# A conditional residual layer on one core: the condition's weights applied to x before the signed products instead of in a second stage

## The chip, the cores and the metric

The kernel runs on one core of a Trainium2 chip. The metric is the device time of one execution in microseconds (us), with each input in memory as the reference has it. Stretches and clocks come from one profiled execution.

## The reference

The batch has 32 samples of 32 rows of 512 numbers. Each sample has a coefficient, a 512x512 mask of zeros and ones (int32, 1 MB a sample, 32 MB in all) and a condition from 0 to 15 that picks one of sixteen 32x32 matrices.

```python
def _L0_cond_ref(hidden_states, W, b, coeff, mask):
    output = jnp.einsum('bsi,oi->bso', hidden_states, W) + b
    sign = (2 * mask - 1).astype(hidden_states.dtype)
    diff = jnp.einsum('bsi,bio->bso', hidden_states, sign)
    return output + diff * coeff[:, None, None]

def _L1_cond_ref(x, weights, condition):
    W = weights[condition]
    return jnp.einsum('bct,bcd->bdt', x, W)
x = x + _L0_cond_ref(x, L0_cond_W, L0_cond_b, condB_coeff, mask_Bx4096x4096_ik1)
x = x + _L1_cond_ref(x, L1_cond_weights, itok_B_0_15)
```

The second line mixes the 32 rows of a sample with each other, the first works along the 512 columns.

## The kernel before

Samples are taken in groups of four (`BG`), eight groups (`G`); four samples of 32 rows fill the 128 partitions. The 512 input columns are split in four blocks `t`, column 4a + t in partition a of block t. All is float32. A matmul of float32 shows as two records on TensorE, a transpose as one.

At the start TensorE turns W into `wT` (L342, with the identity added, so that x itself is in the product) and x into `xT` (L363, in two halves; x's halves lie in the last two slots of `sgn` until then). The gather (L432) picks every sample's 32x32 matrix by a matmul with a table of ones, VectorE turns it (`turn_weights`, L293) into `w2`, GpSimd adds the identity (L177, `w2r`).

Each mask lands in one of eight slots of `raw`. VectorE's `convert` (L275) makes it `sgn` = 2c times mask minus c, also in eight slots. `sample(g, j)` (L394) is TensorE's first stage: `linear` (L384), four matmuls of 32 columns, one for each block and each into its own quarter of the partitions of `acc[j]`, and `signed` (L389), four more into the same quarters. Four matmuls of 32 columns lie in four column groups of the array. ScalarE's `evacuate` (L203) copies `acc[j]` into `x1`. `second_stage(g)` (L409) contracts the 128 partitions, so quarters and rows at once, with `w2r`: one matmul a sample into `mix[g % 2]`. VectorE's `finish` (L299) adds the bias times the column sums of the weights (L456) and writes `y`. The order of each engine's program is written out: the second stage of a group stands behind the first sample of the next group, and VectorE finishes a group behind conversions of a later one, for which it doesn't wait on that finish.

SyncE's queue (L136) issues W, half of x, three masks, the other half of x, and then each mask as soon as the conversion eight masks earlier is done. The last two masks come in six pieces (`PIECES`, L43), of which ScalarE converts three. The stores of all groups stand behind the last piece. The last group has a written-out end (L469 to L497): its last sample in halves and three stores, of 192 KB and two of 32 KB.

All conversions wait for the first stage of eight masks earlier (`acc_done`) alone. Semaphores that the text names: `mask_landed` and `piece_landed` (transfers), `signs` (conversions), `mix_done` (second stage), `y_ready` (finish).

## Time and profile before

| | |
|---|---|
| runs (3) | median 99.9 us, 99.67 to 99.93 |
| profiled execution | 99.79 us, its span 98.0 us |
| granted TensorE clock | 0.999 |
| busy | TensorE matmuls 82.3 us (84%), VectorE 56.7 (58%), ScalarE 27.3 (28%), GpSimd 4.0 (4%) |
| queue of SyncE | 38.77 MB, 96.4% of 16 DMA engines' span |
| memory | read 36.77 MB, written 2.10 MB |

The span goes from the first to the last instruction, and an execution's time lies around it. Busy times of TensorE come from pipelined matmuls, so they say that it works, not that it works at its peak. The chain of waits is followed back from the last instruction, at each step to what released it.

### The profile page before, as it was taken

The page shows a single profiled execution, that of the slowest core. Times are in us where ns is not written, and L with a number is a line of the kernel's source. Part 1 is how long each engine was busy: PE and PEld are TensorE (multiplying, and loading weights), DVE is VectorE, ACT ScalarE, POOL GpSimd, SP SyncE. Part 2 cuts the span into 40 slices and gives each one's busy share as a digit, 9 for nine tenths or more (in the row PEclk, how much of TensorE's full clock was granted, in tenths as well). Part 3 has the DMA queues.
Part 4 walks back from the last instruction along what each step waited for, and adds up shares of the span by engine and source line. Part 5 has one row for each costly group of instructions (what it writes and reads, how often), then busy time and mean ns, then how long its engine had stood idle before and what let it go on. Part 6 is the DMA issues. An engine that isn't in the chain of part 4 may idle for free.

```text
span 98.0 us, 1604 instructions
## 1 busy us (share of the span) xinstructions
PE 82.3 (84%) x678; PEld 30.2 (31%) x678; DVE 56.7 (58%) x62; ACT 27.3 (28%) x44; POOL 4.0 (4%) x8
## 2 busy tenths in 40 slices
PE   0069969999999999999998798779877987799960
PEld 0068952212833272323331131112111221123410
DVE  5022379429298508976556655675557555853860
ACT  0502241302623311222422222222222222227720
POOL 3000000003900000000000000000000000000000
PEclk9999999999999999999999999999999999999999
DMA  1999999999999999999999999999999999999974
GB/s 33 391 406 425 425 421 421 421 415 421 411 428 428 421 425 421 408 425 421 415 425 428 415 421 421 421 421 411 415 418 428 425 421 421 411 400 390 395 300 130
DMA packets 6876, 38.96 MB, mean 398 GB/s; under 512 B 805, under 2 KB 1125, under 8 KB 2646
## 3 DMA queue, kind: packets, MB, share of 16 engines
q1 hardware_dynamic: 6784, 38.77, 96.4%
q8 instruction: 5, 0.08, 0.3%
q10 hardware_dynamic: 86, 0.10, 0.3%
q14 instruction: 1, 0.01, 0.0%
HBM read 36.77 MB, written 2.10 MB: 397 GB/s over the span
## 4 chain that ended last, share of the span: by engine, by line
DMA 59%; PE 29%; DVE 8%; issue 1%; DVEq 1%
DMA raw<-in_mask_Bx4096x_ik_dram 54%; PE acc L391 7%; DVE sgn L282 6%; PE acc L386 5%; DMA x<-in_L_cond_W_dram 5%; PE gat L433 4%; PE acc L350 2%; PE acc L347 2%; PE mix L365 2%; PE mix L406 2%; PE acc L365 1%; PE acc L348 1%; DVE y L300 1%; PE mix L423 1%; PE gat L365 1%
## 5 line engine op out<-in xcount | busy, mean ns | idle before, releaser
L282 DVE TENSOR_SCALAR sgn<-raw,twice_c,minus_c 128x2048 f32<-128x2048 int32 x30 | 39.7, 1342 | 18.6 <-DMA raw<-in_mask_Bx4096x_ik_dram 18.6
L391 PE MATMUL acc<-sgn,xT 128*32 128x512 f32 (+1 forms) x256 | 33.6, 590 | 5.7 <-DVE sgn L282 5.7
L386 PE MATMUL acc<-wT,xT 128*32 128x512 f32 (+1 forms) x256 | 32.8, 586 | 0.9 <-DVE xT L270 0.9
L209 ACT ACTIVATE x<-acc 128x512 f32<-128x512 f32 x31 | 18.5, 598 | 51.3 <-PE acc L391 51.2
L391 PEld LDWEIGHTS acc<-sgn,xT 128*32 128x32 f32 x256 | 7.1, 109 | 28.3 <-DVE sgn L282 19.4
L386 PEld LDWEIGHTS acc<-wT,xT 128*32 128x32 f32 x256 | 8.0, 110 | 20.1 <-issue 20.0
L406 PE MATMUL mix<-x,w2r 128*32 128x512 f32 x62 | 8.4, 594 | 0.0
L347 PE MATMUL acc<-ident,x 128*128 128x128 f32 x8 | 2.7, 429 | 5.9 <-DMA x<-in_L_cond_W_dram 5.9
L300 DVE SCALAR_TENSOR_TENSOR y<-bias_all,w2r,mix 128x512 f32<-128x512 f32 (+1 forms) x8 | 5.9, 743 | 1.9 <-PE mix L406 1.9
L177 POOL TENSOR_TENSOR w2r<-w,ident_c 128x1024 f32<-128x1024 f32 x1 | 3.2, 3212 | 22.0 <-DVE w L295 22.0
L347 PEld LDWEIGHTS acc<-ident,x 128*128 128x128 f32 x8 | 2.2, 323 | 5.8 <-issue 5.8
L295 DVE STREAM_TRANSPOSE w<-gat 128x512 f32<-128x512 f32 x2 | 2.0, 1050 | 3.1 <-PE gat L433 3.1
L433 PE MATMUL gat<-x,onehot 128*128 128x512 f32 x4 | 3.7, 1054 | 0.0
L257 DVE COPY wT<-acc 128x512 f32<-128x512 f32 x2 | 1.4, 692 | 3.7 <-PE acc L350 2.2
L290 DVE TENSOR_SCALAR sgn<-raw,twice_c,minus_c 128x512 f32<-128x512 int32 (+2 forms) x4 | 2.3, 581 | 1.9 <-DMA raw<-in_mask_Bx4096x_ik_dram 1.7
L216 ACT ACTIVATE sgn<-raw,minus_c,twice_c 128x1024 f32<-128x1024 int32 (+2 forms) x3 | 2.7, 885 | 1.5 <-DMA raw<-in_mask_Bx4096x_ik_dram 1.5
L406 PEld LDWEIGHTS mix<-x,w2r 128*32 128x32 f32 x62 | 1.9, 109 | 3.6 <-issue 3.6
L192 ACT ACTIVATE wT<-acc 128x512 f32<-128x512 f32 x2 | 1.2, 597 | 6.3 <-PE acc L350 6.3
L350 PE MATMUL acc<-ident,x 128*128 128x128 f32 x12 | 2.8, 360 | 0.0
L246 DVE TENSOR_SCALAR wrap<-cond_row 1x32 f32<-1x32 int32 x1 | 0.2, 170 | 4.0 <-DMA bias_row<-in_L_cond_b_dram 4.0
L350 PEld LDWEIGHTS acc<-ident,x 128*128 128x128 f32 x12 | 2.2, 218 | 0.1
L456 PEld LDWEIGHTS gat<-ones,w2r 32*128 32x128 f32 x16 | 1.9, 186 | 0.8 <-issue 0.8
(47 smaller groups left out, 33.7 us busy)
## 6 DMA issues: line engine op xcount, KB each, us to landing
raw<-in_mask_Bx4096x_ik_dram SPq DMA_DIRECT2D x30, 1024.0 KB, 18.5
sgn<-in_x_dram SPq DMA_DIRECT2D x2, 1024.0 KB, 11.1
out_dram<-y SPq DMA_DIRECT2D x7, 256.0 KB, 9.0
raw<-in_mask_Bx4096x_ik_dram SPq DMA_DIRECT2D x3, 512.0 KB, 17.4
x<-in_L_cond_W_dram SPq DMA_DIRECT2D x1, 1024.0 KB, 5.0
raw<-in_mask_Bx4096x_ik_dram SPq DMA_DIRECT2D x1, 256.0 KB, 17.6
raw<-in_mask_Bx4096x_ik_dram SPq DMA_DIRECT2D x2, 128.0 KB, 17.4
out_dram<-y SPq DMA_DIRECT2D x1, 192.0 KB, 2.1
```

What stands on the lines that cost most here:

```text
L177: nc.gpsimd.tensor_tensor(w2r[:, :, 0:BG * C].rearrange("p g (b d) -> p g b d", b=BG), w2[:, :, :].rearrange("p (g b) d -> p g b d", b=BG) ...
L209: nc.scalar.activation(x1[:, b % SLOTS, :], acc[j][:, :], ACT.Copy).then_inc(x1_ready, 1)
L216: nc.scalar.activation(sgn[:, BG + j, lo:hi], raw[:, BG + j, lo:hi], ACT.Identity, bias=minus_c[:, b:b + 1], scale=twice_c[:, b:b + 1]).th ...
L282: nc.vector.tensor_scalar(sgn[:, b % SLOTS, :], raw[:, b % SLOTS, :], twice_c[:, b:b + 1], minus_c[:, b:b + 1], ALU.mult, ALU.add).then_in ...
L300: nc.vector.scalar_tensor_tensor(y[p0:p1, g, lo:hi], bias_all[p0:p1, lo:hi], w2r[p0:p1, g, BG * C:BG * C + 1], bank, ALU.mult, ALU.add).th ...
L347: nc.tensor.matmul(to, block_w, ident[:, :], start=True, stop=False)
L350: last = nc.tensor.transpose(to, block_w, ident[:, :])
L365: last = nc.tensor.transpose(xtr[n][t][:, :].rearrange("p (i r) -> p r i", r=T)[:, r, :], x_in[:, n, D * r:D * r + D].rearrange("p (a t) - ...
L386: nc.tensor.matmul(bank[S * t:S * t + S, 0:w], x_of(g, j, t), wT[:, D * t + lo:D * t + lo + w], start=True, stop=False)
L391: return nc.tensor.matmul(bank[S * t:S * t + S, 0:w], x_of(g, j, t), sgn[:, slot, D * t + lo:D * t + lo + w], start=False, stop=True)
L406: return nc.tensor.matmul(bank[S * j:S * j + S, 0:w], w2r[:, g, C * j:C * j + C], x1[:, (BG * g + j) % SLOTS, lo:lo + w], start=True, stop ...
L433: last = nc.tensor.matmul(gat[n][:, :], onehot[:, :, :].rearrange("n t b -> n (t b)"), cw.rearrange("n (c d) -> n d c", c=C)[:, n * NCOND: ...
```

## The change

The second stage goes. For a group, `weigh` multiplies the four samples of x, as they lie in memory (rows of the four samples in the 128 partitions), with the group's `w2`: 128x128, zero outside the four 32x32 blocks on the diagonal, which the gather now makes by sending the other blocks' conditions out of range (`other`). One matmul of 128 columns for each block `t` turns x and mixes its rows. ScalarE copies the result into `xw_now` (`xw_last` for the last group). Then `linear` is four matmuls of 128x512, accumulated over t in one bank, and `signed` sixteen matmuls of 32x512, four blocks times four samples, each sample in its quarter of the partitions, into the same bank `mix`. `finish` reads it as before, with the column sums in `few`. The identity for W comes as `ones_w`, which GpSimd makes in `y` (2048 columns) and VectorE adds while it copies `wT`; the one for the weights is added on the diagonal of `cw`.

`sgn` keeps eight slots, but the first seven groups use the first four and the last group the other four; `raw` still has eight. VectorE waits for `mix_done` before it finishes a group and before it converts for the next. x comes whole ahead of mask 0, in rows of 2 KB. The last two masks come in five pieces, ScalarE converts one, and every group has one store of 256 KB. The arrays `x_in`, `w_in` and `cw` have room of their own. ScalarE has lost all evacuations.

```diff
-    HALF = D // 2
+    HALF = G // 2
+    PIECES = [(2, 0, 2), (3, 0, 2), (2, 2, 4), (3, 2, 3), (3, 3, 4)]
     GAP = P // NCOND
-    PIECES = [(2, 0, 2 * D), (2, 2 * D, 4 * D),
-              (3, 0, 2 * D), (3, 2 * D, 3 * D), (3, 3 * D, 3 * D + HALF), (3, 3 * D + HALF, 4 * D)]
-    assert S == C == 32 and T == BG == 4 and G % 2 == 0 and B * S == 2 * T * P and 2 * NCOND == C
-    x_v = x.rearrange("b s d -> (b s) d").rearrange("(n p r) d -> n p (r d)", n=2, r=T)
+    assert S == C == 32 and T == BG == 4 and G % 2 == 0 and 2 * NCOND == C
+    x_v = x.rearrange("b s d -> (b s) d").rearrange("(n g p) d -> n p g d", n=2, p=P)
...
         sgn = sb("sgn", [P, SLOTS, T * D])
-        x_in = sgn[:, SLOTS - 2:SLOTS, :]
-        xT = sb("xT", [P, T, B * S])
-        x1 = sb("x1", [P, SLOTS, D])
...
-        w2r = sb("w2r", [P, G, BG * C + 1])
+        xw_now = sb("xw_now", [P, T, P])
+        xw_last = sb("xw_last", [P, T, P])
...
+        xw_ps = gat[:, 0, :]
+        mix = gat[:, 1, :]
+        xw_last_ps = acc[:, 0, :]
+        mix_last = acc[:, 1, :]
...
+            def slot_free(b):
+                was = b - SLOTS
+                if was >= 0 and was % BG == BG - 1:
+                    sp.wait_ge(group_ready, was // BG + 1)
+                elif was >= 0:
+                    sp.wait_ge(signs, (BG - 1) * (was // BG) + was % BG + 1)
+            sp.dma_start(w_in[:, :, :], w_v).then_inc(w_landed, 16)
+            for n in range(2):
+                sp.dma_start(x_in[:, HALF * n:HALF * n + HALF, :], x_v[n, :, :, :]).then_inc(x_landed[n], 16)
+            for b in range(B - 2):
+                slot_free(b)
...
+            slot_free(B - 2)
+            slot_free(B - 1)
+            for n, (j, t0, t1) in enumerate(PIECES):
+                lo, hi = D * t0, D * t1
+                sp.dma_start(raw[:, BG + j, lo:hi], mask_v[BG * LAST + j, :, lo:hi]).then_inc(piece_landed[n], 16)
+            for g in range(G):
                 sp.wait_ge(y_ready, g + 1)
                 sp.dma_start(out_v[g, :, :], y[:, g, :]).then_inc(stored, 16)
...
+            nc.gpsimd.memset(cw[:, :], 0.0).then_inc(cw_zero, 1)
...
+            nc.gpsimd.memset(ones_w, 0.0).then_inc(ones_w_zero, 1)
+            pool.wait_ge(ones_w_zero, 1)
+            nc.gpsimd.affine_select(out=ones_w, in_=ones_w, compare_op=ALU.not_equal, fill=1.0,
+                                    base=0, pattern=[[1, T], [-1, D]], channel_multiplier=T)\
+                .then_inc(ones_w_ready, 1)
+            pool.wait_ge(cw_landed, 16)
+            nc.gpsimd.tensor_scalar(cw[:, 0:C * C:C + 1], cw[:, 0:C * C:C + 1], 1.0, None, ALU.add)\
+                .then_inc(cw_ready, 1)
...
+                act.wait_ge(xw_done, g + 1)
+                nc.scalar.activation(xw_now[:, :, :], xw_ps.rearrange("p (t n) -> p t n", t=T), ACT.Copy)\
+                    .then_inc(xw_ready, 1)
+            copy_xw(0)
+            act.wait_ge(xw_last_done, 1)
+            nc.scalar.activation(xw_last[:, :, :], xw_last_ps.rearrange("p (t n) -> p t n", t=T), ACT.Copy)\
+                .then_inc(xw_last_ready, 1)
+            for g in range(1, LAST):
+                copy_xw(g)
```

```diff
+                dve.wait_ge(ready, count)
+                nc.vector.tensor_tensor(wT[:, t:t + 2, :], acc[:, t:t + 2, :],
+                                        ones_w[:, t:t + 2, :], ALU.add)\
+                    .then_inc(wT_ready, 1)
...
+                nc.vector.scalar_tensor_tensor(y[:, g, :], bias_all[:, :], few[:, g:g + 1], bank,
+                                               ALU.mult, ALU.add).then_inc(y_ready, 1)
+            for b in range(B - BG):
+                if b % BG == 0 and b > 0:
+                    dve.wait_ge(mix_done, b // BG)
+                    finish(b // BG - 1, mix)
                 dve.wait_ge(mask_landed[b % SLOTS], 16 * (b // SLOTS) + 16)
-                if b >= SLOTS:
...
+                convert(b, b % BG, 0, T).then_inc(group_ready if b % BG == BG - 1 else signs, 1)
+                if b == 0:
+                    dve.wait_ge(gather_done, 1)
+                    nc.vector.transpose(w2[:, :, :].rearrange("p b d -> p d b"),
+                                        gat[:, :, :].rearrange("p n (d c) -> p (n d) c", c=C)).then_inc(w2_turned, 1)
+            dve.wait_ge(mask_landed[BG], 16 * (LAST // 2) + 16)
+            convert(B - 4, BG, 0, T)
+            dve.wait_ge(mix_done, LAST)
+            finish(LAST - 1, mix)
+            dve.wait_ge(mask_landed[BG + 1], 16 * (LAST // 2) + 16)
+            convert(B - 3, BG + 1, 0, T)
+            for n, (j, t0, t1) in enumerate(PIECES):
+                if n != 1:
+                    dve.wait_ge(piece_landed[n], 16)
+                    convert(BG * LAST + j, BG + j, t0, t1).then_inc(signs_last, 1)
             dve.wait_ge(mix_done, G)
...
+            finish(LAST, mix_last)
```

TensorE's program, mostly new lines:

```diff
+            pe.wait_ge(ones_w_ready, 1)
+            pe.wait_ge(w_landed, 16)
...
+                    last = nc.tensor.transpose(acc[:, t, :].rearrange("p (a q) -> p q a", q=T)[:, q, :],
+                                               w_in[:, q, :].rearrange("p (a t) -> p t a", t=T)[:, t, :],
+                                               ident[:, :])
                 last.then_inc(wT_done, 1)
...
             pe.wait_ge(row_ready, 1)
...
+            nc.tensor.matmul(few[:, 0:T * B + B], ones[0:1, :], row[:, :], start=True, stop=True).then_inc(bc_done, 1)
+            nc.tensor.matmul(bia[:, :], ones[0:1, :], bias_row[:, :], start=True, stop=True).then_inc(bias_done, 1)
             pe.wait_ge(onehot_ready, 1)
-            pe.wait_ge(cw_landed, 16)
+            pe.wait_ge(cw_ready, 1)
...
+            def weigh(to, x_g, w_g):
+                for t in range(T):
+                    last = nc.tensor.matmul(to[:, P * t:P * t + P], x_g.rearrange("p (a t) -> p t a", t=T)[:, t, :],
+                                            w_g, start=True, stop=True)
+                return last
+            def linear(bank, xw):
+                for t in range(T):
+                    nc.tensor.matmul(bank, xw[:, t, :], wT[:, t, :], start=t == 0, stop=False)
+            def signed(bank, xw, slot, j, t):
+                return nc.tensor.matmul(bank[S * j:S * j + S, :], xw[:, t, S * j:S * j + S],
+                                        sgn[:, slot + j, D * t:D * t + D], start=False, stop=t == T - 1)
+            pe.wait_ge(x_landed[0], 16)
             pe.wait_ge(x_landed[1], 16)
...
+            pe.wait_ge(wT_ready, 2)
+            pe.wait_ge(w2_turned, 1)
+            weigh(xw_ps, x_in[:, 0, :], w2[:, 0:BG, :].rearrange("p b d -> p (b d)")).then_inc(xw_done, 1)
+            weigh(xw_last_ps, x_in[:, LAST, :], w2[:, BG * LAST:B, :].rearrange("p b d -> p (b d)"))\
+                .then_inc(xw_last_done, 1)
...
+                nc.tensor.matmul(few[:, g:g + 1], w2[:, BG * g:BG * g + BG, :].rearrange("p b d -> p (b d)"),
+                                 ones[:, 0:1], start=True, stop=True)
+            pe.wait_ge(xw_ready, 1)
+            linear(mix, xw_now)
+            pe.wait_ge(xw_last_ready, 1)
+            linear(mix_last, xw_last)
+            for g in range(LAST - 1):
+                pe.wait_ge(group_ready, g + 1)
+                for t in range(T):
+                    for j in range(BG):
+                        last = signed(mix, xw_now, 0, j, t)
+                last.then_inc(mix_done, 1)
+                weigh(xw_ps, x_in[:, g + 1, :],
+                      w2[:, BG * g + BG:BG * g + 2 * BG, :].rearrange("p b d -> p (b d)")).then_inc(xw_done, 1)
+                pe.wait_ge(xw_ready, g + 2)
+                pe.wait_ge(y_ready, g + 1)
+                linear(mix, xw_now)
+            pe.wait_ge(group_ready, LAST)
+            for t in range(T):
+                for j in range(BG):
+                    last = signed(mix, xw_now, 0, j, t)
+            last.then_inc(mix_done, 1)
```

```diff
+            pe.wait_ge(signs_last, 1)
+            for t in range(2):
+                for j in range(BG - 1):
+                    signed(mix_last, xw_last, BG, j, t)
             pe.wait_ge(signs_act, 1)
...
+                for j in range(2):
+                    signed(mix_last, xw_last, BG, j, t + 2)
+                signed(mix_last, xw_last, BG, 3, t)
+            pe.wait_ge(signs_last, 3)
+            for j in range(2, BG):
+                signed(mix_last, xw_last, BG, j, 2)
+            pe.wait_ge(signs_last, 4)
+            for j in range(2, BG):
+                last = signed(mix_last, xw_last, BG, j, 3)
             last.then_inc(mix_done, 1)
```

The same on the engines' programs, as they are compiled; L numbers are those of each kernel. First the start, GpSimd before (`ident` is the identity, `w` the turned weights) and now:

```order
L167 MEMSET ident 128x128
L169 ISA [waits ident_zero]
L169 AFFINE_SELECT ident<-ident 128x128
L171 IOTA kq 128x1
L177 TENSOR_TENSOR w2r<-w,ident_c 128x8x128 [waits w2_turned,table_step]
```

```order
L171 IOTA kq 128x1
L173 MEMSET ident 128x128
L175 AFFINE_SELECT ident<-ident 128x128 [waits ident_zero]
L177 MEMSET cw 128x1024
L179 MEMSET other 1x128
L181 AFFINE_SELECT other<-other 1x128 [waits other_full]
L184 MEMSET ones 128x128
L186 MEMSET factors 128x32 x2
L188 MEMSET y 128x2048
L190 AFFINE_SELECT y<-y 128x2048 [waits ones_w_zero]
L195 TENSOR_SCALAR cw<-cw 128x32 [waits cw_landed]
```

Behind `ident` stand nine instructions more, the two longest on 2048 columns of `y`, which is `ones_w`; TensorE's first transpose waits for the last but one. TensorE in the start, before up to its first signed matmul, and now:

```order
L350 MATMUL acc<-ident,x 128x128 x4
L347 MATMUL acc<-ident,x 128x128
L348 MATMUL acc<-ident 128x128
L365 MATMUL mix<-ident,sgn 128x128 x4
L365 MATMUL acc<-ident,sgn 128x128 x12
L386 MATMUL acc<-wT,xT 32x512 x4
L423 MATMUL mix<-bias_row,ones 128x512
L391 MATMUL acc<-sgn,xT 32x512 x4
L433 MATMUL gat<-x,onehot 128x512 x2
```

```order
L295 MATMUL acc<-ident,w_in 128x128 x16
L300 MATMUL few<-row,ones 128x160
L302 MATMUL bia<-bias_row,ones 128x512
L307 MATMUL gat<-cw,onehot 128x512 x2
L315 MATMUL gat<-w,x_in 128x128 x4
L315 MATMUL acc<-w,x_in 128x128 x4
L336 MATMUL few<-ones,w 128x1 x8
L321 MATMUL gat<-wT,xw_now 128x512 x4
L321 MATMUL acc<-wT,xw_last 128x512 x4
L324 MATMUL gat<-sgn,xw_now 32x512 x16
```

Between the gather (now L307) and the first signed matmul (now L324) stand two weighings, eight column sums and two linear parts; before, the first signed matmul stood ahead of the gather. Second, one group of the middle, VectorE before and now:

```order
L282 TENSOR_SCALAR sgn<-raw,twice_c,minus_c 128x2048 [waits acc_done,mask_landed4]
L282 TENSOR_SCALAR sgn<-raw,twice_c,minus_c 128x2048 [waits acc_done,mask_landed5]
L282 TENSOR_SCALAR sgn<-raw,twice_c,minus_c 128x2048 [waits acc_done,mask_landed6]
L282 TENSOR_SCALAR sgn<-raw,twice_c,minus_c 128x2048 [waits acc_done,mask_landed7]
L300 SCALAR_TENSOR_TENSOR y<-bias_all,w2r,mix 128x512 [waits mix_done]
```

```order
L261 SCALAR_TENSOR_TENSOR y<-bias_all,few,gat 128x512 [waits mix_done]
L256 TENSOR_SCALAR sgn<-raw,coeffs 128x2048 [waits mask_landed0]
L256 TENSOR_SCALAR sgn<-raw,coeffs 128x2048 [waits mask_landed1]
L256 TENSOR_SCALAR sgn<-raw,coeffs 128x2048 [waits mask_landed2]
L256 TENSOR_SCALAR sgn<-raw,coeffs 128x2048 [waits mask_landed3]
```

The finish stood behind the four conversions of a later group, and stands now ahead of them, at the `mix_done` of the group just before, which the conversions' slots need too. TensorE there, before (a sample and the second stage) and now:

```order
L386 MATMUL acc<-wT,xT 32x512 [waits x1_ready]
L386 MATMUL acc<-wT,xT 32x512 x3
L391 MATMUL acc<-sgn,xT 32x512 [waits signs]
L391 MATMUL acc<-sgn,xT 32x512 x3
L406 MATMUL mix<-x,w2r 32x512 [waits y_ready,x1_ready]
L406 MATMUL mix<-x,w2r 32x512 x3
```

```order
L324 MATMUL gat<-sgn,xw_now 32x512 [waits group_ready]
L324 MATMUL gat<-sgn,xw_now 32x512 x15
L315 MATMUL gat<-w,x_in 128x128 x4
L321 MATMUL gat<-wT,xw_now 128x512 [waits y_ready,xw_ready]
L321 MATMUL gat<-wT,xw_now 128x512 x3
```

One sample's wait for `signs` and its eight matmuls were repeated four times; now one wait for `group_ready` stands ahead of all sixteen signed matmuls, and the next group's linear part behind them. Third, the end of TensorE's program, before and now:

```order
L391 MATMUL acc<-sgn,xT 32x512 [waits signs_act]
L391 MATMUL acc<-sgn,xT 32x512
L391 MATMUL acc<-sgn,xT 32x512 [waits signs]
L391 MATMUL acc<-sgn,xT 32x512
L391 MATMUL acc<-sgn,xT 32x256 [waits signs,signs_act]
L391 MATMUL acc<-sgn,xT 32x256 x2
L391 MATMUL gat<-sgn,xT 32x256 x3
L391 MATMUL acc<-sgn,xT 32x256 [waits signs_act]
L391 MATMUL gat<-sgn,xT 32x256 [waits signs]
L406 MATMUL mix<-x,w2r 32x512 [waits y_ready,x1_ready]
L406 MATMUL mix<-x,w2r 32x512 x2
L406 MATMUL acc<-x,w2r 32x256 [waits x1_ready] x2
```

```order
L324 MATMUL acc<-sgn,xw_last 32x512 [waits signs_last]
L324 MATMUL acc<-sgn,xw_last 32x512 x5
L324 MATMUL acc<-sgn,xw_last 32x512 [waits signs_act]
L324 MATMUL acc<-sgn,xw_last 32x512 x5
L324 MATMUL acc<-sgn,xw_last 32x512 [waits signs_last]
L324 MATMUL acc<-sgn,xw_last 32x512
L324 MATMUL acc<-sgn,xw_last 32x512 [waits signs_last]
L324 MATMUL acc<-sgn,xw_last 32x512
```

L324's x5 behind the wait for `signs_act` are the third block of samples 0 and 1, then the first of sample 3, then the fourth of 0 and 1, then the second of 3; the last four are the third and fourth blocks of samples 2 and 3.

## Rows read from the trace of the kernel before

**Rows 1.** The page, memory traffic in 40 slices of the span, GB/s
```profile
GB/s 33 391 406 425 425 421 421 421 415 421 411 428 428 421 425 421 408 425 421 415 425 428 415 421 421 421 421 411 415 418 428 425 421 421 411 400 390 395 300 130
```

**Rows 2.** The chain of waits in order of time: start us, us, what
```profile
46.11 18.48 DMA raw<-in_mask_Bx4096x_ik_dram
...
84.49 1.36 DVE sgn L282
...
85.89 1.07 PE acc L391 x8
...
95.37 0.41 DVE y L300
```

**Rows 3.** Timeline of VectorE: start us, us, engine line op out<-in [idle before]
```profile
32.31 1.35 DVE L282 TENSOR_SCALAR sgn<-raw,twice_c,minus_c 128x2048 f32<-128x2048 int32 x1 [0.74 <-DMA raw<-in_mask_Bx4096x_ik_dram]
...
37.12 0.75 DVE L300 SCALAR_TENSOR_TENSOR y<-bias_all,w2r,mix 128x512 f32<-128x512 f32 x1 [0.96 <-PE mix L406]
37.78 3.86 DVE L282 TENSOR_SCALAR sgn<-raw,twice_c,minus_c 128x2048 f32<-128x2048 int32 x3
...
82.01 1.35 DVE L282 TENSOR_SCALAR sgn<-raw,twice_c,minus_c 128x2048 f32<-128x2048 int32 x1 [1.14 <-DMA raw<-in_mask_Bx4096x_ik_dram]
83.27 0.74 DVE L300 SCALAR_TENSOR_TENSOR y<-bias_all,w2r,mix 128x512 f32<-128x512 f32 x1
```

**Rows 4.** Timeline of TensorE's matmuls in the middle
```profile
43.63 1.04 PE L391 MATMUL acc<-sgn,xT 128*32 128x512 f32 x8
...
44.49 1.04 PE L386 MATMUL acc<-wT,xT 128*32 128x512 f32 x8
```

**Rows 5.** Stretch, length, busy PE PEld DVE ACT POOL, PEclk, DMA share, GB/s
```profile
57.00:67.00 10.00, 8.41 (x80) 2.10 (x76) 6.04 (x5) 2.39 (x4) 0.00 (x0) 1.00 1.01 419
```

**Rows 6.** The chain of waits at the start
```profile
0.74 4.99 DMA x<-in_L_cond_W_dram
...
6.67 0.43 PE acc L348 x2
...
10.49 0.22 PE acc L348 x2
...
15.72 1.05 PE mix L423 x2
...
17.77 3.62 PE gat L433 x4
```

**Rows 7.** Timeline of GpSimd
```profile
0.73 0.20 POOL L167 MEMSET ident<- 128x128 f32 x1 [0.29 <-POOLq L509]
1.17 0.29 POOL L169 TENSOR_SCALAR_AFFINE_SELECT ident<-ident 128x128 f32<-128x128 f32 x1 [0.23 <-POOL ident L167]
...
23.54 3.21 POOL L177 TENSOR_TENSOR w2r<-w,ident_c 128x1024 f32<-128x1024 f32 x1 [21.99 <-DVE w L295]
```

**Rows 8.** Timeline of the start: a copy, the transpose of the weights, the column sums
```profile
12.38 0.60 ACT L196 ACTIVATE xT<-mix 128x512 f32<-128x512 f32 x1 [0.92 <-PE mix L365]
...
21.42 1.97 DVE L295 STREAM_TRANSPOSE w<-gat 128x512 f32<-128x512 f32 x2 [3.15 <-PE gat L433]
...
34.01 1.94 PE L456 MATMUL gat<-ones,w2r 32*128 32x1 f32 x16
```

**Rows 9.** Timeline of TensorE at the end
```profile
92.74 0.38 PE L391 MATMUL acc<-sgn,xT 128*32 128x256 f32 x1
92.78 0.55 PE L391 MATMUL gat<-sgn,xT 128*32 128x256 f32 x4
```

**Rows 10.** Timeline of the end: pieces converted by ScalarE and VectorE
```profile
88.26 1.24 ACT L216 ACTIVATE sgn<-raw,minus_c,twice_c 128x1024 f32<-128x1024 int32 x1 [0.64 <-DMA raw<-in_mask_Bx4096x_ik_dram]
...
89.54 0.81 DVE L290 TENSOR_SCALAR sgn<-raw,twice_c,minus_c 128x1024 f32<-128x1024 int32 x1 [1.21 <-DMA raw<-in_mask_Bx4096x_ik_dram]
```

**Rows 11.** DMA issues: KB each, us from issue to landing
```profile
out_dram<-y SPq DMA_DIRECT2D x1, 192.0 KB, 2.1
...
out_dram<-y SPq DMA_DIRECT2D x1, 32.0 KB, 1.8
```

More of the change, by code:

```diff
@@ L130, in cond_resid_kernel @@
         stored = sem("stored")
-        last_stored = sem("last_stored")
         block = ctx.enter_context(nc.Block())
@@ L156, in _ @@
[L156 to L163 removed]
+            sp.wait_ge(stored, 16 * G)
         @block.gpsimd
```

370 lines of the change are left out of this document (70 added, 300 removed).

## The prediction

> **What bounds the kernel now.** The page first: the DMA engines move 408 to 428 GB/s from the fourth slice of 40 to the thirty-fifth [rows 1]. The chain of waits agrees: over the middle it is stretches of some 18.5 us of mask transfer with one conversion between them [rows 2]. The timeline of VectorE gives the pace. Mask 7 is in at 32.3 and mask 27 at 82.0 [rows 3]: 20 masks, 2.485 us each, 9.94 us per group of four, so mask b is in at 14.9 + 2.485b, mask 31 at about 91.9. What can be won or lost is what happens after 91.9: the span ends at 98.0. The profiled execution took 99.79 us, 1.8 more than its span, and the median of the runs is 99.9, so a span S stands for S + 1.9. Less than 0.3% (0.3 us) cannot be told from no change.
>
> The engines have slack before: in a stretch of ten microseconds TensorE is busy 8.4 and VectorE 6.0, at a granted clock of 1.00, which is the 2.4 GHz level [rows 5]. They work independently of each other: `sgn` has eight slots.
>
> **The change, part by part.** *The loop over a group.* `sgn` now has four slots for all groups but the last, and VectorE waits for `mix_done` before it converts the next group. So per group, in series: the finish, whose follower starts 0.66 later (37.12 to 37.78); four conversions, 1.26 apart (82.01 to 83.27) and 1.35 for the last [rows 3], 5.1 in all; 0.05 to TensorE (a conversion begins at 84.49 and takes 1.36, TensorE starts at 85.89 [rows 2]); 16 signed matmuls. Four matmuls of 32 columns in four column groups (eight records) follow each other every 0.86 (43.63 to 44.49 [rows 4]) and the last four end 1.07 after their start [rows 2]: 3 x 0.86 + 1.07 = 3.65; 0.05 back. Sum: 0.66 + 5.1 + 0.05 + 3.65 + 0.05 = **9.5 us**, against the 9.94 of the transfers. It keeps up, but gains only 0.44 per group on any lag.
>
> TensorE's other work lies beside VectorE's 5.8 us: four weighing matmuls of 128 columns, eight records of 0.11 (a pair takes 0.22 at 10.49 [rows 6]) and 0.2 of drain, 1.1; ScalarE's copy 0.6 [rows 8] and its two hops 0.1; the linear part, four matmuls of 128x512, 0.86 each by the same rate per column, 3.44. Together 5.3. If that cover went (the linear part at the gather's 1.81 per matmul, 3.62 for two [rows 6]) TensorE would bound; that is a rival below.
>
> *The second stage, the evacuations by ScalarE, x's 32 transposes and the 0.9 us of `L406` per group go.* None ended a wait of the middle, so they are worth nothing there.
>
> *The start.* Here the change costs. TensorE now waits for GpSimd's `ones_w`. From [rows 7]: 128 columns take 0.20 as memset and 0.29 as select; with 0.1 of each fixed, 0.8 and 1.5 ns per column. Then `ident` is done at 1.6, `cw` (1024 columns) takes 0.9, the small tables 1.0, `ones_w` 1.7 to fill, 0.2 wait, 3.1 to select: **8.7**. A faster GpSimd gains at most 3.0, since W isn't in before 5.73 [rows 6]; a slower one costs: at the 3.1 ns per column of the tensor_tensor [rows 7], the select takes 6.4 and all is 3.3 later. I take 8.7, by the rows of the same operations. Then, in TensorE's order: 16 transposes, one record of 0.21 each (a pair takes 0.43 at first [rows 6]), to 12.1; the broadcast 0.5 and the bias 1.05 to 1.7 [rows 6] to 14.0; the gather 3.62 [rows 6] to 17.6. VectorE meanwhile makes `onehot`, two sums of 128x1024 from PSUM (some 1.28 each, 0.74 per 512 [rows 3] less one fixed part) and conversion 0: hidden under the gather, which leaves it about 0.7. Then its transpose of `w2`, 1.97 [rows 8], to 19.7; two weighings 1.95, to 21.7; eight column sums 1.9 [rows 8], to 23.6; **two** linear parts, 6.9, to 30.5, since the last group's stands ahead of the first signed matmul; signed 3.65 with 0.15 of hops: `mix_done` of group 0 at **34.3**. Masks 1 to 3 are converted long before.
>
> *The lag.* Group 6's `mix_done` comes at 34.3 + 6 x 9.5 = **91.3**. With no lag it would be mask 27's landing 82.0 + 1.35 + 0.05 + 3.65 = 87.05. So the lag is 4.2 us at the end; it was 6.9 and had six groups to shrink. For no lag group 0 would have to be done by 30.1.
>
> *Transfers.* The masks' slots are released later: mask 12 needs conversion 4, at 34.3 + 0.66 + 1.35 = 36.3, and is due at 44.7. A transfer alone needs about 2.1 [rows 11] and 2.5 of moving. Not starved; SP's issues and stores follow. x comes in rows of 2 KB and ahead of mask 0: the slices in which 2 KB rows are stored show 390 to 400 GB/s for 421 [rows 1], so 2 MB may put the masks 0.3 later, hidden by the lag; without the lag it would count in full.
>
> *The end.* Conversion 28 is done while VectorE waits for 91.3. Then finish to 92.0, conversion 29 to 93.25, the first piece (0.81 [rows 10]) to 94.05; the other three are done by 95.7 (0.72 apart for 1024 columns, 0.45 for 512). ScalarE's piece (1.24 [rows 10]) has long been ready. From 94.1 TensorE has 16 matmuls, four in each column group. Here the order matters, since it isn't the even order of the middle: three, three, then two and one of column group 3, twice, then two, two. The end of before shows that column groups run past one another: `acc`'s fourth block (its second record at 92.74) runs ahead of `gat` records that stand before it in the program (92.78) [rows 9]. So each column group takes its own 4 x 0.86: 94.1 + 3.44 + 0.2 = **97.75**. Finish 0.8, to 98.55. Before, VectorE's last piece ends at 95.78 [rows 2] and the span 2.22 later with a 32 KB store; a store of 192 KB landed 0.3 later than one of 32 KB [rows 11], so 256 KB costs 2.6: span **101.15**. Gone from the tail are ScalarE's evacuations and the last second stage; they don't pay for the lag. 101.15 + 1.9 = **103.0 us**.
>
> **Rivals.**
> *The column groups run in order.* Then the 16 are six steps of 0.86 (3, 3, 3, 3, 2, 2), 5.2 for 3.44: span 102.9, **104.8 us**. For it: before, nothing had to run past more than six records, here column group 3's first stands behind eight matmuls. Against it: [rows 9]. Chance 0.17. The Trainium skill, "TensorE: Matmul & The Clock Gate" (Part 3: Packing small matmuls), says that matmuls start and end strictly in program order; by that rule this rival would be the forecast. The trace disagrees, by the 0.04 us between 92.74 and 92.78.
>
> *A later start.* The select at 3.1 ns per column (+3.3), or TensorE staying at the rate of its first microseconds, where a pair of records takes 0.43 and not 0.22 [rows 6], through the gather (up to +3.6): either moves 34.3, and the end with it, **106.3 us**. For the second: before, the pair of 0.22 comes at 10.49, 4.8 us after the first record, with true matmuls among the transposes. Chance 0.16. The Trainium skill, same page (Part 4: PE-mode transpose), says that transposes don't engage the fast clock as matmuls do; no row here separates the two.
>
> *TensorE's rate drops in the last group*, after about 2.8 us of idleness (91.3 to 94.1), at the 1.2 GHz level: 3.44 becomes 6.9, **106.4 us**. Before, its longest waits in the middle were under 1 us. Chance 0.05.
>
> *The linear part at the gather's rate*: 7.24 for 3.44, TensorE's loop 3.65 + 1.8 + 7.24 = 12.7 per group, seven times, about **130 us**. Against: a 128x128 pair takes 0.22 with contiguous columns, and only the gather's were strided. Chance 0.03.
>
> *It catches up* (the faster side). If group 0 is done by 30.1, everything is paced by the transfers: the point that decides is whether the start is 4.2 us shorter than I make it, or the loop 0.7 shorter. ScalarE's piece is then ready at 90.8, column group 3 needs four matmuls from there, 94.4, finish 95.2, span 97.4 to 97.8: **99.3 to 99.7 us**. For it: GpSimd's rate is the least sure term, and it could give 3.0 of the 4.2. Chance 0.12, split 0.07 faster and 0.05 the same.
>
> **How the numbers follow.** The forecast has 0.47: 103.0. The range leaves out catching up and the linear rival (0.15): from 101.0, a start 2 us shorter, to 106.6, the late start. Faster 0.07, same 0.05, slower 0.88.
>
> **What would show it.** Right: VectorE's waits change from DMA to `mix_done`; finishes 9.5 apart, the first at 34.3; the last at 91.3 with every mask long landed; TensorE first busy at about 8.7; the transfers still at 420 GB/s to 92 and then idle. Wrong: conversions that wait for masks in the later groups (caught up), finishes more than 9.9 apart (TensorE binds, or the clock fell), gaps in the transfers before 90 (slots released too late), or an end of TensorE more than 3.7 after the first piece (in order).

## The result, and the profile after

The changed kernel took 109.7 us in the median (108.97 to 116.04, 4 runs), the kernel before beside it 99.9. The ratio is 1.096, 95% interval 1.085 to 1.106: slower, as forecast, but by 9.8 us instead of 3.1, and outside the range that was given (101.0 to 106.6). Ratios and intervals here compare fast executions alone, those within 1.5% of the fastest of their kernel; the profiled executions of experiments 1, 3, 5 and 6 are slower ones, so of these only single stretches are read. The profiled execution took 108.97 us, its span is 106.8. Against the forecast span of 101.15 that is 5.65 us to explain.

Two rows of the page after, the granted clock and the rate of the memory, in 40 slices of 2.67 us:

```profile
PEclk9999985589999999999999999999999999996699
...
GB/s 43 375 364 383 435 426 420 420 417 426 423 423 411 423 423 420 423 420 420 426 420 420 423 414 417 426 420 420 423 414 430 414 394 397 406 209 100 0 0 98
```

The transfers still run at some 420 GB/s, fall off near 94 us and leave the last slices almost empty, where in [rows 1] they ran to the end. They no longer bound the kernel. The chain of waits says what does (start us, us, what; the start, two of the groups, and the end):

```profile
5.42 1.93 POOL y L190
...
7.40 3.69 PE acc L295 x16
...
12.77 3.63 PE gat L307 x4
...
16.42 1.90 DVE w L273
...
18.46 2.21 PE gat L315 x8
20.66 1.76 PE acc L315 x8
22.43 1.68 PE few L336 x16
...
31.08 3.57 PE gat L324 x32
34.65 2.08 PE gat L315 x8
...
36.76 0.61 ACT xw_now L211
...
37.41 3.70 PE gat L321 x8
41.11 3.57 PE gat L324 x32
...
91.21 3.62 PE gat L324 x32
94.82 0.02 issue
94.84 0.75 DVE y L261
95.60 1.99 DVE sgn L256 x2
97.59 0.04 issue
97.63 5.95 PE acc L324 x32
103.58 0.02 issue
103.60 0.75 DVE y L261
```

From 31.08 to 94.82 no transfer and no conversion stands in it. A group is signed matmuls 3.57, weighing 2.08, ScalarE's copy 0.61, the linear part 3.70, with hops 10.02 us, six times over; that is TensorE and one wait of TensorE. VectorE, whose side of the loop the forecast made 9.5 us long (with TensorE's signed matmuls in it), waits for TensorE in every group: on the page its idle time ahead of the finishes is 35.9 us, released by the signed matmuls, and ahead of all conversions 1.0 us. The page's groups (line engine op, out<-in, form xcount | busy us, mean ns | idle before):

```profile
L256 DVE TENSOR_SCALAR sgn<-raw,coeffs 128x2048 f32<-128x2048 int32 (+2 forms) x34 | 40.8, 1260 | 1.0 <-DMA raw<-in_mask_Bx4096x_ik_dram 1.0
L321 PE MATMUL gat<-wT,xw_now 128*128 128x512 f32 x56 | 25.9, 605 | 4.1 <-ACT xw_now L211 4.1
...
L261 DVE SCALAR_TENSOR_TENSOR y<-bias_all,few,gat 128x512 f32<-128x512 f32 x7 | 5.3, 752 | 35.9 <-PE gat L324 35.9
L315 PEld LDWEIGHTS gat<-w,x_in 128*128 128x128 f32 x56 | 13.6, 326 | 8.8 <-issue 8.8
L315 PE MATMUL gat<-w,x_in 128*128 128x128 f32 x56 | 15.0, 416 | 2.1 <-DVE w L273 2.1
```

The first end of the signed matmuls is at 34.65 (forecast 34.3), the seventh at 94.83 (91.3), the end of the last 16 matmuls at 103.58 (97.75), and the span ends 2.45 after the last finish. So of the 5.65 us the start has 0.35, the loop 3.2, the end 2.3, and the tail gives 0.2 back.

### The profile page after: what moved, and what is told of

Read it like the earlier page. It is cut to its first block, busy times and chain, and to the rows that moved or that the text cites. A ratio compares the mean times of both kernels' runs of the same rounds, so it can differ in the third digit from the quotient of the medians.

```text
span 106.8 us, 1016 instructions
## 1 busy us (share of the span) xinstructions
PE 87.1 (82%) x424; PEld 41.7 (39%) x424; DVE 52.4 (49%) x50; ACT 7.9 (7%) x11; POOL 6.6 (6%) x16
## 4 chain that ended last, share of the span: by engine, by line
PE 82%; POOL 6%; DVE 5%; ACT 3%; issue 1%; POOLq 0%
PE gat L321 24%; PE gat L324 23%; PE gat L315 14%; PE acc L324 6%; PE acc L295 3%; ACT xw_now L211 3%; PE gat L307 3%; PE acc L321 3%; DVE sgn L256 2%; POOL y L190 2%; DVE w L273 2%; PE acc L315 2%; POOL y L188 2%; PE few L336 2%; DVE y L261 1%
## 5 line engine op out<-in xcount | busy, mean ns | idle before, releaser
L256 DVE TENSOR_SCALAR sgn<-raw,coeffs 128x2048 f32<-128x2048 int32 (+2 forms) x34 | 40.8, 1260 | 1.0 <-DMA raw<-in_mask_Bx4096x_ik_dram 1.0
L321 PE MATMUL gat<-wT,xw_now 128*128 128x512 f32 x56 | 25.9, 605 | 4.1 <-ACT xw_now L211 4.1
L324 PE MATMUL gat<-sgn,xw_now 128*32 128x512 f32 x224 | 25.5, 595 | 0.0
L261 DVE SCALAR_TENSOR_TENSOR y<-bias_all,few,gat 128x512 f32<-128x512 f32 x7 | 5.3, 752 | 35.9 <-PE gat L324 35.9
L315 PEld LDWEIGHTS gat<-w,x_in 128*128 128x128 f32 x56 | 13.6, 326 | 8.8 <-issue 8.8
L315 PE MATMUL gat<-w,x_in 128*128 128x128 f32 x56 | 15.0, 416 | 2.1 <-DVE w L273 2.1
L321 PEld LDWEIGHTS gat<-wT,xw_now 128*128 128x128 f32 x56 | 10.1, 190 | 15.3 <-issue 10.0
L324 PEld LDWEIGHTS gat<-sgn,xw_now 128*32 128x32 f32 x224 | 6.6, 109 | 17.9 <-issue 13.3
L211 ACT ACTIVATE xw_now<-gat 128x512 f32<-128x512 f32 x7 | 4.2, 597 | 68.1 <-PE gat L315 68.1
L324 PE MATMUL acc<-sgn,xw_last 128*32 128x512 f32 x32 | 5.9, 761 | 2.9 <-DVE sgn L256 2.9
L324 PEld LDWEIGHTS acc<-sgn,xw_last 128*32 128x32 f32 x32 | 1.4, 134 | 7.3 <-DVE sgn L256 3.8
L307 PE MATMUL gat<-cw,onehot 128*128 128x512 f32 x4 | 3.7, 1054 | 0.0
L321 PE MATMUL acc<-wT,xw_last 128*128 128x512 f32 x8 | 3.6, 592 | 0.0
L321 PEld LDWEIGHTS acc<-wT,xw_last 128*128 128x128 f32 x8 | 1.5, 190 | 1.9 <-issue 1.9
```

What stands on the lines that cost most here:

```text
L211: nc.scalar.activation(xw_now[:, :, :], xw_ps.rearrange("p (t n) -> p t n", t=T), ACT.Copy)\
L256: return nc.vector.tensor_scalar(sgn[:, slot, lo:hi], raw[:, b % SLOTS, lo:hi], twice_c[:, b:b + 1], minus_c[:, b:b + 1], ALU.mult, ALU.add)
L261: nc.vector.scalar_tensor_tensor(y[:, g, :], bias_all[:, :], few[:, g:g + 1], bank, ALU.mult, ALU.add).then_inc(y_ready, 1)
L307: last = nc.tensor.matmul(gat[:, n, :], onehot[:, :], cw[:, :].rearrange("n (c d) -> n d c", c=C)[:, n * NCOND:n * NCOND + NCOND, :], star ...
L315: last = nc.tensor.matmul(to[:, P * t:P * t + P], x_g.rearrange("p (a t) -> p t a", t=T)[:, t, :], w_g, start=True, stop=True)
L321: nc.tensor.matmul(bank, xw[:, t, :], wT[:, t, :], start=t == 0, stop=False)
```

## The experiments

All kernels but the ninth and the tenth are the changed kernel with the edit shown.

**1. A contiguous operand for the weighing.** ScalarE copies a group of x so that block t's 128 columns lie side by side, ahead of time; the matmuls read the copy.

```diff
+            def copy_x(g, slot):
+                nc.scalar.activation(xc[:, slot, :, :], x_in[:, g, :].rearrange("p (a t) -> p t a", t=T), ACT.Copy)\
+                    .then_inc(xc_ready, 1)
...
-                    last = nc.tensor.matmul(to[:, P * t:P * t + P], x_g.rearrange("p (a t) -> p t a", t=T)[:, t, :],
+                    last = nc.tensor.matmul(to[:, P * t:P * t + P], x_g[:, t, :],
```

> Theory A, that TensorE's own chain sets the pace and that a weighing takes 2.1 us because its stationary operand is read with a stride of four: ScalarE lays x out block by block, a weighing falls to 4 x 0.22 + 0.2 = 1.1 us, TensorE's chain to about 9.05 us, VectorE's loop (9.5) takes over, finishes are 9.5 apart, the first mix_done comes some 2 us earlier (32.7), the seventh at about 89.7, span about 101.7, 103.8 us. Rival B, that a weighing is slow for another reason (two records of 128 columns, the change between 128 and 32 columns, the clock): it stays at 2.1, finishes stay 10.0 apart, span 106 to 107.

Measured: ratio 1.050, interval 1.044 to 1.056; of the changed kernel's 9.6% nearly half is gone, and the spans of its two shortest executions, 101.6 and 102.1 us, lie at the 101.7 that was expected. One group of the profiled execution's chain:

```profile
68.69 0.75 DVE y L274
69.44 5.04 DVE sgn L269 x4
74.48 0.04 issue
74.52 3.69 PE gat L337 x32
...
78.23 0.75 DVE y L274
```

The loop is now 9.54 us, and it is the forecast's own: finish, four conversions, signed matmuls. The weighing has left the chain. (That execution took 111.67 us, its first `mix_done` came at 40.04 instead of near 32.7: matmuls of its start took twice their time, which the last section returns to.) So the sum of 9.5 was right, and it did not hold because TensorE's side was longer than the 9.0 it had been given.

**2. An even order for the last 16 matmuls.** TensorE waits for ScalarE's piece, too, and then takes block after block, four column groups each.

```diff
+            for t in range(T):
+                if t == 2:
+                    pe.wait_ge(signs_last, 3)
+                elif t == 3:
+                    pe.wait_ge(signs_last, 4)
+                for j in range(BG):
+                    last = signed(mix_last, xw_last, BG, j, t)
```

> The last sixteen signed matmuls in four even steps over the column groups. Theory C, that matmuls start in program order: before this edit six steps of 0.86 and a slow stretch made 5.95 us, now four steps, 3.65 and the slow stretch (0.6) and at most 0.3 of waits, 4.2 to 4.5 us, span 105.2. Rival D, that column groups run past each other as I had forecast, and that the clock alone made 3.65 into 5.95: it stays at 5.9, span 106.8.

Measured: ratio 1.090 (1.083 to 1.096), not to be told from 1.096. In the trace the last 16 took 5.21 us for 5.95. That is one step of 0.86 less, near enough, but 1.5 more than four steps. The granted clock says where the 1.5 is (columns: window, PE busy and count, clock, DMA share, GB/s):

```profile
98.00:100.00 2.00, 1.39 (x8) 0.57 0.07 25
100.00:102.00 2.00, 2.00 (x16) 0.57 0.00 0
102.00:104.00 2.00, 1.77 (x20) 1.00 0.00 0
```

**3. TensorE kept busy before the end.** Three linear matmuls into an unused bank stand in the pause after `mix_done`.

```diff
+            for t in range(3):
+                nc.tensor.matmul(acc[:, 2, :], xw_last[:, t, :], wT[:, t, :], start=True, stop=True)
             pe.wait_ge(signs_last, 1)
```

> Three matmuls of 128x512 into an unused bank fill 2.6 of the 2.85 us in which TensorE idles ahead of the last signed matmuls; the granted clock then stays at 1.00 to the end. Theory C (in order, six steps): 5.95 falls to 5.4, span 106.2. Rival D (clock alone): 5.95 falls to 3.7, span 104.5. If the clock has no part in it: 5.95 stays.

Measured: the whole kernel told nothing (107.25 to 113.52, no usable ratio), since the clock fell elsewhere: it read 0.64 and 0.51 from 24 to 28 us, and 0.50 from 70 to 72. The last 16 tell something: started at 100.65, 4.52 us, at a clock of 1.00. So the lower clock cost 1.4 us, and what is left without it is five steps of 0.86 and the 0.2 of drain, neither four nor six. It does not follow that the pause brought the lower clock: the clock had fallen earlier in this execution, and experiments 5 and 7 keep the pause and have the clock at 1.00 behind it.

**4. The finish behind the last pieces.** VectorE finishes the seventh group after it has converted everything, so that TensorE has no pause.

```diff
             for b in range(B - BG):
...
-            dve.wait_ge(mix_done, LAST)
-            finish(LAST - 1, mix)
...
+            dve.wait_ge(mix_done, LAST)
+            finish(LAST - 1, mix)
             dve.wait_ge(mix_done, G)
             finish(LAST, mix_last)
```

> VectorE finishes group 6 behind the last conversions instead of ahead of them. They need no bank and no slot that TensorE holds, so they are done by 92 to 94 and TensorE goes from group 6 to group 7 without its pause of 2.85 us, and at the full clock: the end's 5.95 becomes 5.4 by theory C (3.7 by rival D). Span 106.8 - 2.85 - 0.55 = 103.4 (101.7 by D). A rival for the pause itself, that it was a transfer and not VectorE's order: the pieces land by 92, so nothing of it should stay.

Measured: ratio 1.057 (1.055 to 1.059), span 103.5. The end of its chain:

```profile
92.41 3.57 PE gat L324 x32
95.98 4.32 PE acc L324 x30
```

The last 16 follow the 16 before them without a gap and take 4.49 us in all (4.32 from where the chain takes them up), with a clock of 1.00 in every window from 94 to 102. The 16 ahead of them, in the even order, took 3.57: one step of 0.86 less. It is five steps for the second time, with every piece converted beforehand. The span is 3.3 us shorter with no change to the loop, although the first `mix_done` came 1.2 later (35.86), so the end gave back 4.5: the pause of 2.8 and the rest from the last 16.

**5. An earlier start.** TensorE turns W without waiting for `ones_w`; VectorE waits for it instead.

```diff
-            pe.wait_ge(ones_w_ready, 1)
+            pe.wait_ge(ident_ready, 1)
             pe.wait_ge(w_landed, 16)
...
+            dve.wait_ge(ones_w_ready, 1)
```

> TensorE's first transpose waits for the identity alone and no longer for GpSimd's 2048-column table, so it starts when W is in, at about 5.8 instead of 7.4. If the chain from the first transpose to the end has no slack, as theory A says, everything comes 1.6 us earlier: first mix_done 33.0, span 105.2. Rival: the start is held by the tables, the masks' transfers or the gather's inputs (the weights' copy was ready at 8.6), and less than 0.5 is left of it.

Missed: ratio 1.090 (1.086 to 1.093). TensorE did start earlier, but VectorE's program is in order. The turning of w2 stands behind conversion 0, and that waits for mask 0:

```profile
2.25 12.04 DMA raw<-in_mask_Bx4096x_ik_dram
...
14.32 1.35 DVE sgn L260
15.66 1.81 DVE w L277
...
17.61 2.21 PE gat L320 x8
```

The weighing starts at 17.61 for 18.46, and the clock in this run read half until 29, so that its first `mix_done` came at 37.7. In its last group the pause ahead of the last 16 stands as before, 2.86 us, and the clock is at 1.00 behind it:

```profile
102.36 4.53 PE acc L329 x30
```

The term that the forecast feared most, GpSimd's `ones_w`, has mask 0 right behind it.

**6. Contiguous weighing, eight slots, finishes off the chain.** Edits 1 and 4, with all eight slots of `sgn` used in turn and VectorE finishing a group two conversions into the next.

```diff
-                if b % BG == 0 and b > 0:
+                if b % BG == 2 and b > BG:
                     dve.wait_ge(mix_done, b // BG)
...
-                convert(b, b % BG, 0, T).then_inc(group_ready if b % BG == BG - 1 else signs, 1)
+                convert(b, b % SLOTS, 0, T).then_inc(group_ready if b % BG == BG - 1 else signs, 1)
```

> x laid out contiguously as in e1, sgn in eight slots again, and the finish of a group in the middle of the next group's conversions, the last behind them all. Theory A: neither the weighing nor VectorE's loop binds, TensorE's chain 3.6 + 1.16 + 0.67 + 3.7 = 9.1 us is left and then the transfers (9.94): the signed matmuls start 9.1 apart until the lag is gone (first at about 29 to 36, by the clock at the start), then 9.9; no pause ahead of the last sixteen. Span 97 to 99 where the start is quick. Rival: the four slots were not what made 9.54 in e1 (a signed group starts 0.42 behind the last conversion there), spacing stays 9.5 and span above 101.

Measured: ratio 1.014 (1.006 to 1.022); the two shortest spans, 98.6 and 98.7, lie in the expected range. In the profiled one, whose first `mix_done` came at 39.98, the lag never closed, and TensorE alone makes the loop to the end:

```profile
63.55 3.57 PE gat L336 x32
67.12 1.10 PE gat L327 x8
...
68.24 0.61 ACT xw_now L213
...
68.89 3.70 PE gat L333 x8
72.59 3.57 PE gat L336 x32
```

9.05 us per group, and the weighing is 1.10, the forecast's number to the digit: with a contiguous operand.

**7. No pause at the start.** Two matmuls into an unused bank, after `wT` is ready, cover TensorE's wait for w2.

```diff
+            for t in range(2):
+                nc.tensor.matmul(acc[:, 2, :], ident[:, :], wT[:, t, :], start=True, stop=True)
             pe.wait_ge(w2_turned, 1)
```

> Two idle matmuls of 128x512 into an unused bank in the 2.1 us in which TensorE waits for the turned weights. Theory E, that the clock falls to its lower level because of that pause (granted 0.50 from 16 to 22 us in the changed kernel) and that this is what makes its executions differ by 1 to 7 us: the first mix_done comes at 34 in every profile, the runs lie within 1 us of each other, the median is 108.5. Rival: the fall comes from the gather before it, whose strided operand keeps TensorE at half rate, and the matmuls change nothing.

Missed: ratio 1.110 (1.107 to 1.114), the slowest of all. That the executions would lie within 1 us did come true, 110.62 to 111.26, but they are equally slow: each has a mean granted clock of 0.953. The clock:

```profile
12.00:16.00 4.00, 4.00 (x6) 0.77 1.00 418
16.00:20.00 4.00, 4.00 (x12) 0.80 1.01 422
20.00:24.00 4.00, 4.00 (x27) 1.00 1.01 422
24.00:28.00 4.00, 4.00 (x6) 0.57 1.01 420
```

TensorE is busy in all of it and the clock falls twice, and once more from 80 to 84 (0.69); the linear parts that begin at 23.82 and 78.90 took 5.24 and 5.40 us for 3.54 and 3.70 in the changed kernel's chain. The pause at the start is not what lowers it there. Nor does the pause ahead of the last 16 do it by itself, which this kernel has too (TensorE waits from 94.82 to 97.63 in the changed kernel, here from 97.93 to 100.74): the clock reads 1.00 from 98 on, and the same 16 matmuls in the same order take 1.4 less than the changed kernel's 5.95:

```profile
98.71 1.99 DVE sgn L256 x2
...
100.74 4.53 PE acc L324 x30
```

**8. All of it.** Edits 5, 6 and 7, and ScalarE taking the third piece, the last 16 matmuls in the order in which their pieces are ready.

```diff
-                if n != 1:
+                if n != 2:
...
+            for ready, of in [(1, [(0, 0), (0, 1)]), (2, [(0, 2), (1, 0), (0, 3), (1, 1)]),
+                              (3, [(1, 2), (2, 0), (1, 3), (2, 1)]), (4, [(3, 0), (3, 1)]), (5, [(3, 2)]),
+                              (0, [(2, 2), (2, 3)]), (6, [(3, 3)])]:
```

> e5, e6 and e7 together, and the last sixteen matmuls in the order in which their pieces are ready, ScalarE converting the third piece instead of the second. Theory A with C: first mix_done at about 31, lag gone by group 5, last piece in at 92, TensorE done at 94.0, finish 94.8, store landed and span over at 97.2: 99.2 us, 0.6% faster than before. Rival: the transfers or the clock leave it as before or slower (over 99.8).

Missed: ratio 1.007 (1.004 to 1.009), 100.5 us, where 99.2 had been expected. Its chain is that of the kernel before again, stretches of mask transfer [rows 2]; the transfers bind. But they end later. Conversion 27 in VectorE's timeline:

```profile
82.94 1.35 DVE L273 TENSOR_SCALAR sgn<-raw,coeffs 128x2048 f32<-128x2048 int32 x1 [1.15 <-DMA raw<-in_mask_Bx4096x_ik_dram]
```

Mask 27 is converted 0.9 us later than in [rows 3]. The change has a second cost, which the longer loop had covered.

**9 and 10. What of x makes the masks late.** Both are the kernel *before*. In 9 x is loaded in rows of 2 KB, in the places in the queue that it had (so each partition holds other rows of x, and the output is computed from these; the work is the same). In 10 x keeps its 8 KB rows and goes whole ahead of mask 0.

```diff
-    x_v = x.rearrange("b s d -> (b s) d").rearrange("(n p r) d -> n p (r d)", n=2, r=T)
+    x_v = x.rearrange("b s d -> (b s) d").rearrange("(n g p) d -> n p g d", n=2, p=P)
```

```diff
+            sp.dma_start(x_in[:, 1, :], x_v[1, :, :]).then_inc(x_landed[1], 16)
             for b in range(B - 2):
                 load_mask(b)
-                if b == 2:
-                    sp.dma_start(x_in[:, 1, :], x_v[1, :, :]).then_inc(x_landed[1], 16)
```

> The kernel before, with x loaded in rows of 2 KB as in the changed kernel, at the places in the queue where it was; its rows lie in other partitions, so the output's rows are computed from other rows of x, with the same work. Theory F (the small rows of x lower the rate of the first transfers, and every mask after them lands later; so far seen only as page GB/s 364 320 361 for 391 406 425): the last masks land about 0.5 us later and the span is 0.5 longer, 100.4 us. Rival G (the later masks come from the order, x whole ahead of mask 0, or from nothing of x): no change, 99.9 us within 0.2.

> The kernel before, with both halves of x ahead of mask 0, in rows of 8 KB as before. Theory F: no more bytes and no smaller rows, so the last mask lands when it did, 99.9 us; TensorE's start is a little earlier, which is worth nothing. Rival G: masks land up to 0.9 us later (the eight slots fill later, or the queue's order matters), 100.3 to 100.8 us.

Measured: 9 has 100.4 us, ratio 1.007 (1.006 to 1.008); 10 has 99.7, ratio 0.999 (0.998 to 1.001). Conversion 27 of 9, then of 10:

```profile
82.74 1.34 DVE L282 TENSOR_SCALAR sgn<-raw,twice_c,minus_c 128x2048 f32<-128x2048 int32 x1 [1.14 <-DMA raw<-in_mask_Bx4096x_ik_dram]
```

```profile
81.94 1.35 DVE L281 TENSOR_SCALAR sgn<-raw,twice_c,minus_c 128x2048 f32<-128x2048 int32 x1 [1.14 <-DMA raw<-in_mask_Bx4096x_ik_dram]
```

The rows are the cost, 0.7 us; the order costs nothing. The other 0.2 of experiment 8 is within what single executions differ by: experiment 11 has the same loads, and conversion 27 begins at 82.63 there. The weighing needs one row of x a group in each partition, so this comes with the change.

**11. The last group stored in halves.** Edit 8, with samples 28 and 29 finished and stored first.

```diff
+            for ready, lo, hi in [(half_done, 0, 2 * S), (mix_done, 2 * S, P)]:
+                dve.wait_ge(ready, 1 if lo == 0 else G)
+                nc.vector.scalar_tensor_tensor(y[lo:hi, LAST, :], bias_all[lo:hi, :], few[lo:hi, LAST:G],
+                                               mix_last[lo:hi, :], ALU.mult, ALU.add).then_inc(y_ready, 1)
```

> All edits together as in e8_all, and the last group finished and stored in halves: samples 28 and 29 as soon as their matmuls are done, samples 30 and 31 at the end, so that the last store has 128 KB for 256. TensorE's last 16 end as before, near 95.0; VectorE's first half lies in its wait; the last finish of 64 partitions still takes 0.75; the store lands 0.2 to 0.4 earlier (2.66 from finish to the span's end with 256 KB, 2.2 in the kernel before with 32 KB). 100.2 us, for 99.9 of before: the same or 0.3% slower. If the tail after the last finish doesn't depend on the store's size, 100.5.

Measured: 100.1 us, ratio 1.004 (1.002 to 1.005). A little was won, but not by the store: the span ends 2.7 after the last finish, as with 256 KB, and the 0.2 of its profiled execution comes from matmuls that ended at 94.73 for 94.97, where the masks had landed 0.3 earlier. So this run does not show that the halves are worth anything. This is the best version with the change, and it is still 0.4% slower than the kernel before.

**12. The gather read contiguously.** It leaves w2 with other elements of the table.

```diff
-                    cw[:, :].rearrange("n (c d) -> n d c", c=C)[:, n * NCOND:n * NCOND + NCOND, :],
+                    cw[:, n * D:n * D + D],
```

> The changed kernel with the gather's moving operand read contiguously (512 columns in a row for columns 32 apart); w2 then holds other elements of the table, the work is the same. Theory H (TensorE's clock falls at the start because the gather's 128x512 matmuls run at half their rate by the strided read, twice as long with half the columns): the gather takes 1.75 for 3.65 and the clock stays at 1.00 up to 16 us; w2 is turned 1.9 earlier, the first signed group starts near 29 for 31, and as TensorE's chain of 10.0 per group never waits, the end is 1.9 to 2.5 earlier: 106.7 to 107.3 us. Rival I (it falls after a stretch with only transposes and one-row matmuls, whatever the gather does): the clock reads 0.5 between 14 and 20 all the same, the gather still takes 1.75 to 3.5, and the gain is 0.5 to 1.9 us.

Inconclusive on its question: ratio 1.097 (1.092 to 1.101), no gain at all, and the gather took 3.78 us. In the profiled execution the bias's matmul ahead of it took 1.91 for 1.06, so TensorE ran at half its rate there, although the granted clock reads 1.00. A contiguous read at half rate and a strided one at either rate take the same time here; what the contiguous one would take at the full rate, no run shows.

## Where the prediction was right and wrong

*The step that failed* is the weighing's price, "eight records of 0.11 (a pair takes 0.22 ...) and 0.2 of drain, 1.1". It took 2.08. The 0.22 came from L348 [rows 6], whose stationary operand is `ident`, contiguous. The weighing's is every fourth element of x. The trace of before had that shape too, in L347, W read with the same stride of four, in the chain right ahead of the row that was used:

```profile
10.04 0.45 PE acc L347 x2
```

Four pairs of 0.45 and the drain are 2.0. TensorE's sum then is 3.57 + 2.08 + 0.61 + 3.70 and the hops, 10.02, over VectorE's 9.5 and over the transfers' 9.94: the lag grows by 0.08 in each of six groups where it was to shrink by 0.44. That is the 3.2 us of the loop. (The linear part was undersized too, 3.70 for 3.44; with the weighing as forecast this alone leaves TensorE's loop at 9.05, below VectorE's.) "It keeps up, but gains only 0.44" was wrong in sign; experiments 1 and 6 show it from both sides (9.54 and 9.05 with the operand copied). The forecast called the rest of TensorE's work "beside" VectorE's with 0.5 us to spare, and priced the one operand on which that rested by the neighbour's row. The Trainium skill, "SBUF — State Buffer" (Door 1: The DMA port swizzle), says that reads of SBUF come in lines of 16 bytes and that each access that crosses to a new line pays; at a stride of four float32 every element is one. The trace agrees with that: the weight load has a mean of 326 ns here and 323 in L347, against 190 in L321, and 210 for the weighing's own in experiment 6. The Trainium skill's sentence there also lets one stride for free by four float32; measured, a stride of four was not free, a weighing took 2.08 us for 1.10.

*The end* was to take 3.65 us from the first piece and took 5.95. Two terms: the order costs one step of 0.86 (experiments 3, 4 and 7: five steps, not four), and the clock about 1.4 (the same 16 took 4.53 in 5 and 7 at a clock of 1.00). The forecast had both as rivals, each for the whole: in order six steps, and the half clock throughout, after the pause. Half of each came, or a little less. That the clock falls after a pause of this length is not shown: it fell behind the pause in the changed kernel and in 1, 2 and 12, and did not in 5 and 7. That column groups run past one another was right, but [rows 9] shows them doing it over at most six records, and they did it here over about one step of four matmuls. The Trainium skill, "TensorE: Matmul & The Clock Gate" (Part 3: Packing small matmuls), has them strictly in order; by that the 16 would take six steps, 5.2 us with nothing for the drain, and at a clock of 1.00 they took 4.49.

*The start* came out right, 34.65 for 34.3, by luck: two errors cancel. `ones_w` was done at 7.35 and not 8.7 (the select of 2048 columns took 1.93, not 3.1; the terms given for it add up to 8.5, too). The two weighings took 3.97, not 1.95. Here the stride and the clock, 0.50 from 16 to 22 us, lie on top of one another, and either would be nearly enough: the strided two took 3.61 in 7, mostly at a clock of 1.00, two contiguous ones 1.78 in 11, and 3.76 in 1, where matmuls of the start ran at half their rate. So the rival of a start at the lower rate came in part, and was hidden by GpSimd. (The pair of 0.22 that was quoted against it comes 4.6 us after the first record, not 4.8.) The rest stood: transposes 3.69 for 3.4, gather 3.63, w2's turning 1.90, sums 1.68, linear parts 6.97, signed 3.57.

*x's rows of 2 KB* were put at 0.3 us and hidden by the lag. Hidden they were; they cost 0.7 (experiment 9).

*Right*: the loop of VectorE, 9.5 (9.54); the transfers, not starved; the first piece converted 2.8 us after `mix_done`; the tail, 2.45 for 2.6. *Catching up* needed 4.2 us in the start; with contiguous operands, eight slots and no finish in the chain it did catch up (8 and 11), and came to 100.1 and not 99.3; the 0.7 of x's rows is the size of that difference.

## What to carry to other kernels

Price a matmul by a row with the same layout of *both* operands; a row of the same line count, shape and type with a contiguous operand was off by a factor of two, and the right row stood beside it. A sum that meets the measured time is no proof of its terms: the start's did, with two of them off by 1.35 and 2.0. Where two engines' loops stand within 10% of each other and of the transfers, every term of the shorter one has to be priced as carefully as those of the longer. And work taken off an engine that waits for transfers pays nothing, while what the new form needs of the loads (here rows of 2 KB) is paid on the path.

## What the runs showed that was not expected

The granted clock falls in this kernel where TensorE works without a pause. In the trace after, it read 0.80 from 14 to 16 and 0.50 from 16 to 22, with TensorE busy from 7.40 on and its first pause at 16.4. In experiment 7 it fell three times. A fall lasts some 3 to 7 us, in 5 once 17 (12 to 29 us, partly without work for TensorE), and a linear part in it takes 1.7 to 2.2 longer. The kernel before read 0.999. Between 60 us and the last matmul each of the changed kernel, 1, 2, 3, 5, 7 and 12 has exactly one fall: in the last 16 in the changed kernel, 1, 2 and 12, in a linear part in 3, 5 and 7 (from 68.9, 90.8 and 79.0). Experiments 4 and 6, whose finish stands behind the last conversions, have none. What brings a fall on is open: it wasn't the pause at the start (7), the pause ahead of the last 16 doesn't suffice (5 and 7), and 12 told nothing of the gather.

Nor is the granted clock all that makes the times of one kernel spread: of experiment 1 one execution took 105.36 us at a mean of 1.00, another 103.75 at 0.966.

In experiments 1 and 6 matmuls near the start took twice their time (bias 1.71 for 0.86, column sums 3.20 for 1.68, linear part 6.50 for 3.54), in 2, 4, 11 and 12 the bias's alone of these, while the granted clock read 1.00 in every window there. So that row doesn't show every such stretch; the mean duration of a known matmul does.
